# Start of a transformer block: order of the weight loads, place of the later modulation parts, and the waits of the first units

### What does this kernel compute?

```python
mod = silu(c) @ ada_w.T + ada_b                      # 32 x 3456
shift_msa, scale_msa, gate_msa, shift_mlp, scale_mlp, gate_mlp = split(mod, 6)
gate_msa, gate_mlp = tanh(gate_msa), tanh(gate_mlp)
h = rmsnorm(x, g1) * (1 + scale_msa) + shift_msa
q, k, v = split(h @ qkv_w.T + qkv_b)                 # per head
q, k = rmsnorm(q, qg) * 36 ** -0.5, rmsnorm(k, kg)
o = softmax(q @ k.T) @ v
x = x + gate_msa * (o @ proj_w.T + proj_b)
h2 = rmsnorm(x, g2) * (1 + scale_mlp) + shift_mlp
return x + gate_mlp * (gelu(h2 @ fc1_w.T + fc1_b) @ fc2_w.T + fc2_b)
```

### What was edited?

The loads of the four qkv weight groups go ahead of the modulation weights from half 4 on; x of batch 2 is loaded earlier, the last two halves of the modulation weights too, and the row of the fc2 bias later. Modulation parts 2, 3, 4 and 5 move from units 0, 1, 3 and 4 to units 2, 3, 4 and 5, and with them their copies, tanh and coefficients. The conversion of weight group 3 moves from unit 1 to unit 2. In batch 0 a unit waits apart for the high part, the low part and the tail rows of its weight group, where it waited for all of them before its first product; the tail rows of group 0 are converted after the modulated x. The diff:

```diff
--- before.py
+++ after.py
@@ -286,6 +286,7 @@
         tanh_done = sem("tanh_done")
         gb2_done = sem("gb2_done")
         w_hi_done = sem("w_hi_done")
+        w_tails_done = sem("w_tails_done")
         w_split = sem("w_split")
         bias_hi_done = sem("bias_hi_done")
         bias_split = sem("bias_split")
@@ -392,22 +393,24 @@
             load_ada(2)
             for i, g in enumerate((g1, g2, qg, kg)):
                 sp.dma_start(gains[:, i:i + 1], g.partition_broadcast(P)).then_inc(gains_in, 16)
-            sp.dma_start(fc2_b_rows, fc2_b.partition_broadcast(B)).then_inc(fc2_b_in, 16)
             sp.wait_ge(bias_zeroed, 2)
             load_bias(0)
             load_ada(3)
-            load_w(0)
+            for n in range(2):
+                load_w(n)
             sp.wait_ge(x_scaled, 1)
             sp.dma_start(xin[:, :], x[1]).then_inc(x_in, 16)
-            load_w(1)
-            load_ada(4, 5)
             load_w(2)
             load_w(3)
-            load_ada(6, 7)
+            load_ada(4, 5, 6)
             load_w(4)
-            load_ada(8, 9)
             load_bias(1)
             load_w(5)
+            sp.dma_start(fc2_b_rows, fc2_b.partition_broadcast(B)).then_inc(fc2_b_in, 16)
+            load_ada(7)
+            sp.wait_ge(x_scaled, 2)
+            sp.dma_start(xin[:, :], x[2]).then_inc(x_in, 16)
+            load_ada(8, 9, 10, 11)
 
 
             sp.wait_ge(tanh_done, 2)
@@ -416,7 +419,6 @@
             sp.wait_ge(gb2_done, 1)
             sp.dma_start(gb2_d, gb2_rows).then_inc(gates_out, 16)
             sp.wait_ge(gates_out, 48)
-            load_ada(10, 11)
             for n in range(EARLY):
                 load_w1_pair(sp, early_pairs[n], n, fc1_w, fc1_tail, tiles_in)
 
@@ -424,11 +426,12 @@
                 if early == 2:
                     x1_out_of(b - 2)
 
-                sp.wait_ge(x_scaled, b + 2)
+                if early >= 1:
+                    sp.wait_ge(x_scaled, b + 2)
                 if isinstance(b, int) and b + 2 >= B:
                     sp.wait_ge(x1_out, 32)
                     sp.dma_start(xin[:, :], x1_d[b + 2 - B]).then_inc(x_in, 16)
-                else:
+                elif early >= 1:
                     sp.dma_start(xin[:, :], x[bass.ds(b + 2, 1), :, :].rearrange("a t d -> (a t) d")
                                  ).then_inc(x_in, 16)
                 if early >= 1:
@@ -493,7 +496,7 @@
                 if isinstance(b, int) and b == 0:
                     pe.wait_ge(row_done, 2)
                 elif isinstance(b, int) and b == 1:
-                    pe.wait_ge(tanh_done, 2)
+                    pe.wait_ge(coef_made, 2)
                 elif isinstance(b, int) and b == 2:
                     pe.wait_ge(coef_made, 4)
                 else:
@@ -514,9 +517,11 @@
             passes = [(True, wq_hi, k) for k in range(KF)] + [(True, wq_lo, k) for k in range(KF)]
             passes += [(True, wq_x, KF)] + [(False, wq_hi, k) for k in range(KF)] + [(False, wq_y, KF)]
 
-            def qkv(g, parity, first, last_):
+            def qkv(g, parity, first, last_, early):
                 for n in range(first, last_):
                     hi, w, k = passes[n]
+                    if early == 0 and n in (0, KF, 2 * KF):
+                        pe.wait_ge({0: w_hi_done, KF: w_split, 2 * KF: w_tails_done}[n], g + 1)
                     a = h_hi[:, parity, :] if hi else h_lo
                     mov = w[:, g * GC:(g + 1) * GC] if k == KF else w[:, k, g * GC:(g + 1) * GC]
                     ins = nc.tensor.matmul(q_ps[:, g % 2, 0:GC], a[:, k * P:(k + 1) * P], mov,
@@ -597,32 +602,29 @@
                     if early > 0 or g >= 2:
                         pe.wait_ge(qk_scaled, u - 1)
                         pe.wait_ge(v_left, u - 1)
-                    qkv(g, parity, 0, BEFORE_SCORES[g])
+                    qkv(g, parity, 0, BEFORE_SCORES[g], early)
                 if two:
                     scores(u)
-                if early == 1 and g < 2:
-                    coef_part(2 + g)
+                if early == 1 and g in (1, 2):
+                    coef_part(1 + g)
                 if run:
-                    qkv(g, parity, BEFORE_SCORES[g], 9)
+                    qkv(g, parity, BEFORE_SCORES[g], 9, early)
                     if g == 0:
                         pe.wait_ge(h_split, b + 1)
-                    qkv(g, parity, 9, 14)
+                    qkv(g, parity, 9, 14, early)
                 if three:
                     pe.wait_ge(probs_split, u - 2)
                     pe.wait_ge(v_parts, u - 2)
                     if early > 0:
                         pe.wait_ge(o_normed, u - 3)
                     values((g + 1) % 4)
-                if early == 0:
-                    if g == 0:
-                        ada_part(2, y_ps)
-                    if g == 1:
-                        pe.wait_ge(tanh_done, 1)
-                        ada_part(3, y_ps)
-                    if g == 3:
-                        pe.wait_ge(h_made, 2 * KT)
-                        ada_part(4, y_ps)
+                if early == 0 and g == 3:
+                    pe.wait_ge(tanh_done, 1)
+                    ada_part(3, y_ps)
                 if early == 1 and g == 0:
+                    pe.wait_ge(tanh_done, 2)
+                    ada_part(4, y_ps)
+                if early == 1 and g == 1:
                     pe.wait_ge(coef_made, 3)
                     ada_part(5, y_ps)
                 if g == 0 and early == 2:
@@ -635,6 +637,7 @@
                     o_transposed(b - 1)
                 if g == 3 and early == 1:
                     pe.wait_ge(w_split, len(steps))
+                    pe.wait_ge(w_tails_done, len(steps))
                     pe.wait_ge(bias_split, 2)
                 if two and g in PROBS_FIRST:
                     probs_transposed(u, early > 0 or g >= 3)
@@ -644,11 +647,12 @@
                     stacks_transposed(u, early > 0 or g >= 2)
                 if two and g not in PROBS_FIRST:
                     probs_transposed(u, early > 0 or g >= 3)
+                if early == 0 and g == 2:
+                    pe.wait_ge(h_made, 2 * KT)
+                    ada_part(2, y_ps)
 
             def batch(b, early, parity):
                 for g in range(G):
-                    if early == 0:
-                        pe.wait_ge(w_split, g + 1)
                     slot(b, g, early, parity)
 
             pe.wait_ge(coef_made, 2)
@@ -676,9 +680,16 @@
                     act.wait_ge(w_split, n - 1)
                 c = slice(c0, c0 + cols)
                 nc.scalar.activation(hi[:, :, c], raw[:, :, c], ACT.Copy)
-                nc.scalar.activation(aside[64:128, (n % 2) * GC:(n % 2) * GC + cols], x_raw[64:128, c], ACT.Copy)
+                nc.scalar.activation(aside[64:128, (n % 2) * GC:(n % 2) * GC + cols], x_raw[64:128, c], ACT.Copy
+                                     ).then_inc(w_hi_done, 1)
+                if n >= 1:
+                    w_tails(n)
+
+            def w_tails(n):
+                _, c0, cols, (_, x_raw, y_raw), (_, _, x_, y_) = steps[n]
+                c = slice(c0, c0 + cols)
                 nc.scalar.activation(x_[0:64, c], x_raw[0:64, c], ACT.Copy)
-                nc.scalar.activation(y_[0:64, c], y_raw[0:64, c], ACT.Copy).then_inc(w_hi_done, 1)
+                nc.scalar.activation(y_[0:64, c], y_raw[0:64, c], ACT.Copy).then_inc(w_tails_done, 1)
 
             def bias_hi(i):
 
@@ -731,6 +742,7 @@
             for k in range(ACT_BLOCKS):
                 modulate(0, k)
             h_hi_of(0, 0)
+            w_tails(0)
             w_hi(1)
 
             def exps():
@@ -769,9 +781,12 @@
                     nc.scalar.activation(v_part(g, 0), q_ps[:, g % 2, QK:GC].rearrange("p (a b) -> p a b", b=HD),
                                          ACT.Copy).then_inc(v_first, 1)
 
-                if early == 0 and g != 2:
-                    w_hi((2, 3, None, 4)[g])
+                if early == 0 and g == 3:
+                    tanh_of(2, 0)
+                if early == 0 and g != 1:
+                    w_hi((2, None, 3, 4)[g])
                 if early == 1 and g == 0:
+                    tanh_of(3, 1)
                     w_hi(5)
                     bias_hi(1)
                 if two and g in PROBS_FIRST:
@@ -786,8 +801,6 @@
                     probs_hi_of(u, early > 0 or g >= 3)
                 if g == 0:
                     square_x(b + 1)
-                if early == 0 and g < 2:
-                    tanh_of(2 + g, g)
                 if g == 2:
                     act.wait_ge(x_t, b + 2)
                     act.wait_ge(h_split, b + 1)
@@ -956,8 +969,8 @@
                         dve.wait_ge(exp_done, HG * (u - 2))
                     nc.vector.tensor_reduce(neg_max[:, :], ts_ps[:, :].rearrange("p (a b) -> p a b", b=T), AX_X, ALU.max,
                                             negate=True).then_inc(max_done, 1)
-                if early == 1 and g < 2:
-                    coef_out(2 + g)
```

(22 more changed lines are left out.)

### Where does the old version spend its time?

The page is one execution under the profiler, slowest core; times in us unless marked ns, Lnnn a source line. Parts: engine busy times, 40 slices in busy tenths (PEclk is TensorE's granted clock), DMA queues, the critical chain, the costliest instruction groups (busy, mean ns, idle before and its releaser), DMA issues.

```text
span 1739.7 us, 35691 instructions
## 1 busy us (share of the span) xinstructions
PE 1691.3 (97%) x11672; PEld 1545.1 (89%) x11672; DVE 1139.2 (65%) x2718; ACT 957.2 (55%) x2165; POOL 505.4 (29%) x740
## 2 busy tenths in 40 slices
PE   6999999999999999998799999999999999999998
PEld 3699999999999999997798888888888999999998
DVE  4788888888888888886542334423246766766675
ACT  4777777777777777776664435434434333333332
POOL 1355555565555565554001112111100000000000
PEclk8999999999999999998799999999999999999999
DMA  9501111111111111112546767666456676666665
GB/s 253 161 29 54 35 47 54 54 54 54 36 45 54 54 54 54 35 48 76 170 157 210 245 233 248 229 233 227 161 180 211 210 219 203 208 216 209 206 209 173
DMA packets 111149, 243.96 MB, mean 140 GB/s; under 512 B 12129, under 2 KB 26733, under 8 KB 111089
## 3 DMA queue, kind: packets, MB, share of 16 engines
q1 hardware_dynamic: 111088, 243.17, 43.4%
HBM read 157.97 MB, written 85.16 MB: 140 GB/s over the span
## 4 chain that ended last, share of the span: by engine, by line
PE 49%; DMA 1%; ACT 1%; DVE 1%; SPq 0%; issue 0%; ACTq 0%; DVEq 0%
PE acc L1445 25%; PE acc L1486 22%; PE acc L1429 1%; DMA gelu_sums<-g 0%; DMA w_lo_raw<-fc_w_dram 0%; DMA w_x_raw<-fc_tail_dram 0%; ACT g L1539 0%; ACT h L1510 0%; DVE w_lo L1628 0%; ACT w_hi L126 0%; DVE w_lo_raw L1623 0%; SPq L119 0%; DVE c L1679 0%; SPq L1329 0%; DVE c L1657 0%
## 5 line engine op out<-in xcount | busy, mean ns | idle before, releaser
L1097 POOL TENSOR_TENSOR rpow<-ssg,minus_half 128x8 f32<-128x8 f32 x128 | 222.5, 1739 | 314.0 <-DVE ssg L1002 314.0
L1486 PE MATMUL acc<-w_hi,a_hi 128*128 128x288 f32 x1008 | 299.6, 297 | 3.9 <-DVE a_lo L1650 3.8
L1486 PE MATMUL acc<-w_lo,a_hi 128*128 128x288 f32 x1008 | 296.5, 294 | 0.0
L1486 PE MATMUL acc<-w_hi,a_lo 128*128 128x288 f32 x1008 | 296.2, 294 | 0.0
L1550 ACT ACTIVATE a_hi<-a_lo_raw 128x896 fp32r<-128x896 f32 x144 | 137.1, 953 | 216.6 <-PE acc L1486 215.8
L1539 ACT ACTIVATE g<-acc,fc_b 128x512 f32<-128x512 f32 (+1 forms) x162 | 102.2, 638 | 236.3 <-PE acc L1445 230.4
L739 ACT ACTIVATE pr<-ts_ps,neg_max 128x128 f32<-128x128 f32 x512 | 145.4, 366 | 96.5 <-DVE neg_max L957 96.2
L1486 PEld LDWEIGHTS acc<-w_hi,a_hi 128*128 128x128 f32 x1008 | 189.4, 188 | 7.5 <-issue 4.4
L1486 PEld LDWEIGHTS acc<-w_lo,a_hi 128*128 128x128 f32 x1008 | 189.8, 188 | 0.0
L1486 PEld LDWEIGHTS acc<-w_hi,a_lo 128*128 128x128 f32 x1008 | 189.7, 188 | 0.0
L1637 DVE TENSOR_TENSOR g<-g 128x256 f32<-128x256 f32 (+1 forms) x81 | 31.9, 394 | 225.3 <-ACT g L1539 225.3
(11 more groups left out here) (184 smaller groups left out, 3830.6 us busy)
## 6 DMA issues: line engine op xcount, KB each, us to landing
a_lo_raw<-gelu_sums SPq DMA_DIRECT2D x144, 384.0 KB, 3.2
gelu_sums<-g SPq DMA_DIRECT2D x63, 768.0 KB, 3.9
xin<-x_dram SPq DMA_DIRECT2D x32, 288.0 KB, 2.9
xres<-x_dram SPq DMA_DIRECT2D x32, 288.0 KB, 3.1
gate<-gate_msa_rows SPq DMA_DIRECT2D x32, 288.0 KB, 4.0
x_after_attention<-x SPq DMA_DIRECT2D x32, 288.0 KB, 2.1
row<-x_after_attention SPq DMA_DIRECT2D x32, 288.0 KB, 4.5
bias<-gated_fc_bias_rows SPq DMA_DIRECT2D x32, 288.0 KB, 4.6
```

The source lines that it names most:

```text
L1097: nc.gpsimd.tensor_tensor(rpow[:, :], ssg[:, :], minus_half[:, :], ALU.pow).then_inc(qk_pow, 1)
L1486: ins = nc.tensor.matmul(acc[:, bank, 0:NH], a[:, s, :], w[:, s, :], start=(k == 0 and j == 0), stop=(k == MP - 1 and j == 2))
```

### How fast was the old version?

| | before |
|---|---|
| time, median of three | 1735.83 us |
| the profiled execution's own time | 1742.17 us |
| its span | 1739.7 us |
| granted TensorE clock, mean | 0.987 |
| TensorE (PE) busy | 1691.3 us, 97% |
| VectorE (DVE) busy | 1139.2 us, 65% |
| ScalarE (ACT) busy | 957.2 us, 55% |
| GpSimd (POOL) busy | 505.4 us, 29% |

### Did it help?

The edit cost 0.64% of the run time.

The changed kernel takes 1748.92 us (median of 7 runs, 1747.39 to 1750.49) against 1736.39 us for the kernel before in the same comparison: ratio 1.0064, 95% interval 1.0049 to 1.0078. It is slower by 11.1 us (0.0064 x 1736.39), 8.5 to 13.5 us by the interval; the two medians by themselves lie 12.5 us apart.

What follows compares the result with a forecast made beforehand. The prediction took TensorE to bound the whole kernel, held up by its own queue where the change acts. Added waits of 13.4 us against 6.4 us saved made it 7 us slower: 1742.8 us, from 1735 to 1749.

Steps and rivals of the forecast that it cites:

- The savings: Waits of TensorE around the first units: 2.0 us at the first unit, 3.1 us, and probably 1.3 us; 6.4 us in all.
- 2.0 at the first unit: Ahead of unit 0: TensorE no longer waits for the low part and starts at about 26.7 us instead of 28.7.
- 3.1 for a modulation half: TensorE's idle time waiting for a modulation half, 3.1 us, was claimed to go.
- 1.3 for a copy: TensorE's idle time waiting for a copy, 1.3 us, was claimed probably to go.
- The first new gap: After unit 1, at about 34.4 us: TensorE has nothing until q and k of unit 0 are stacked; 4 us.
- The second: Unit 2: part 2 waits for the modulated x, which ScalarE reaches only after converting group 3; about 6 us.
- The waits for the two tanh: Parts 3 and 4 each wait for a tanh behind the exponentials, squares and v copy; 1.7 us apiece.
- the added waits: The gaps after unit 1 and in unit 2 plus the waits of parts 3 and 4: 13.4 us added.
- each still takes 5.04 us: Modulation parts on TensorE: they are moved, not removed, and each takes 5.04 us as before.
- nothing later gives it back: Rest of the kernel: the 7 us lost stays lost, since TensorE stays the bound.

### Why was the prediction right, and what it left out?

The main cause of the measured loss is that the modulation parts were moved behind the units whose waits they had filled. With the parts in their new units and the weight groups loaded as before the kernel was 0.97% slower (interval 0.76 to 1.19); with the new load order alone 0.34% (0.15 to 0.53); with the separate waits alone 0.11% (-0.03 to 0.26), which is no difference that can be measured; with all three 0.64% (0.49 to 0.78). The conversion of weight group 3 moved together with the parts and has a share in the loss: with it put behind the modulated x the changed kernel was 0.41% slower (0.26 to 0.56).

- The forecast was slower by 7 us, 1742.8 us with a range of 1735 to 1749. The direction was right, and the measured loss is 11.1 us. That 1748.92 us lies inside the range, by 0.08 us, is luck; laid on the 1735.83 us that the forecast started from, 0.64% makes 1746.9 us. The outcome that the forecast held likeliest, within 0.5% (chance 0.60), did not come; slower by over 0.5% had 0.35.
- The savings were put at 6.4 us: 2.0 at the first unit, 3.1 for a modulation half, 1.3 for a copy. The waits for them shrank by 1.47 (6.85 to 5.38), 3.07 and 1.32, 5.86 in all. In its trace unit 0 starts 1.34 us earlier, not 2.0: ScalarE came to the modulated x 0.91 us sooner after it began weight group 0 (2.24 us instead of 3.15), as argued, but in this execution it began that group 0.35 us later.
- The first new gap, after unit 1, was put at 4 us. It measured 4.12, and it ended with the q and k stack of VectorE, as argued.
- The second, ahead of part 2 in unit 2, was put at 6 us and measured 5.23. The reason given, that the conversion of weight group 3 now stands ahead of the modulated x on ScalarE, held: with that conversion put behind the modulated x the gap was 2.22 us.
- The waits for the two tanh were put at 1.7 us apiece and measured 1.63 and 1.54.
- So the added waits are 12.52 us (forecast 13.4), less the 5.86 saved 6.66 us (forecast 7.0). The sum of the waits was right.
- What failed is the step that took the moved parts, and the units between, to last as long as before ("each still takes 5.04 us"). Behind the gaps TensorE ran for a time at a granted clock of 0.50, 1.2 GHz instead of 2.4: part 2 took 7.42 us instead of 5.04, and the stretch of unit 2 with its stacks 7.04 us (39.75 to 46.79) instead of 5.65 (49.37 to 55.02). These two are 3.77 us. With 42 unused products in the two gaps the clock was 1.00 from 40 to 60 us, part 2 took 5.04 us again, and the stretch from the start of unit 0 to that of unit 6 fell from 65.01 to 61.72 us (52.97 in the kernel before). The waits' 6.66 us and these 3.77 us make 10.4 of the 10.7 us by which unit 6 starts later.
- That nothing later gives it back held to the end of the attention stage: unit 6 starts 10.7 us later, products near the end of that stage 11.1 us. The two profiled executions then end only 8.9 us apart, because at the passage to the MLP stage products of the kernel before ran slower in its one; over all runs the loss is 11.1 us.
- What the forecast did not see is that the load order alone would lose time too. It moves the halves of part 2 behind four weight groups, so that part 2, in its old place in unit 0 and with only the loads reordered, waited 4.87 us for them and then took 7.79 us. So the two costs don't simply add: from the start of unit 0 to that of unit 6, moving the parts cost 15.2 us with the old load order and 6.8 us with the new one.

The Trainium skill ("TensorE: Matmul & The Clock Gate", the part on the HAM clock gate) says that the array has these two clocks, that the lower one is the default and that activity releases the higher. The trace agrees: in the changed kernel the granted clock was 0.50 from 40 to 42 us, behind the first gap, 1.00 from 44 to 46 us, once products had run again, and 0.50 from 54 to 56 us, in part 2 behind the second gap.

### What carries over to other kernels?

Work that is independent of a filling pipeline is the filler of its waits: before moving it, write down which wait it covers, and price the wait that opens when it has gone. Where TensorE will be idle for some microseconds, add slower products behind the gap to the gap itself, as a possible cost: here that was 3.8 us on 9.4 us of gaps, and nothing behind the waits of 1.5 and 1.6 us. A load order and a work order belong together: from the start of unit 0 to that of unit 6, the weight groups first were a gain of 3.1 us with the modulation parts late and a loss of 5.2 us with them early.

### What did the runs show of the hardware that was not expected?

The length of a wait did not tell what followed it. In the kernel before, part 3 ran at 5.02 us behind a wait of 3.07 us; with the separate waits alone it took 7.70 us behind 3.86 us; with the modulated x ahead of the conversion of weight group 3, part 2 took 6.73 us behind only 2.22 us, and there the clock fell while it ran: granted 1.00 from 46 to 47 us, 0.50 from 47.5 to 50. In the changed kernel the waits of 1.5 and 1.6 us for the tanh were followed by parts at 5.04 us.

The same code behind the same wait also differs between executions. Near the end of the attention stage, which no kernel here changes, eight projection products (`y_ps<-wp_hi,ot_hi`) follow a wait of 1.04 to 1.14 us in all eight traces: they took 1.33 us in four of them and 2.04 to 2.29 in the other four. So one trace doesn't say whether the next product group behind such a wait is fast.

The kernel before ranged from 1732.91 to 1743.47 us over 30 runs, and the mean granted clock went with it: runs at 0.991 or 0.992 took 1732.91 to 1737.98 us, runs at 0.986 to 0.988 took 1738.60 to 1743.47. In which stage they lost the clock was not traced. The profiled execution of the kernel before, at 1742.17 us and 0.987, is one of the longer ones.
